# Values ahead of queries and keys, two tiles in one projection, and a new order of all engines' work

## The diff under test

1. `BATCHES` of the first attention goes from three batches to two: the queries and keys of tiles 0 and 1 are made by one set of matmuls, 185 columns wide, and their biases and masks are put on in one operation per half. Tile 2 stays by itself, and the second attention keeps three batches.
2. `values(0, 0)` stands ahead of the first keys, `values(0, 1)` ahead of the first scores, and `values(0, 2)` ahead of the second scores; `values_out` moves with them.
3. `spread_weights` issues one copy per call; seven of the first group's eight copies stand ahead of `send_values(1, 2)`, and the eighth behind it, where before all eight stood ahead.
4. The orders of TensorE, ScalarE and VectorE are laid anew, and the banks are given out anew. Nothing else of the arithmetic changes.

```diff
-BATCHES = (((0,), (1,), (2,)), ((0,), (1,), (2,)))
+BATCHES = (((0, 1), (2,)), ((0,), (1,), (2,)))
...
-            def spread_weights(k):
+            def spread_weights(k, e):
...
-                sp.wait_ge(c_sb, GROUPS[k][-1] + 1)
-                for e in range(E):
-                    sp.dma_start(cb[:, e, n0:n1], combT[e:P:E, n0:n1].unsqueeze(1).to_broadcast([P // E, E, n1 - n0])).then_inc(in_cb[k][e], 16)
+                if e == 0:
+                    sp.wait_ge(c_sb, GROUPS[k][-1] + 1)
+                sp.dma_start(cb[:, e, n0:n1], combT[e:P:E, n0:n1].unsqueeze(1).to_broadcast([P // E, E, n1 - n0])).then_inc(in_cb[k][e], 16)
...
             send_values(1, 1)
-            spread_weights(0)
+            spread_weights(0, 0)
...
+            spread_weights(0, 6)
             send_values(1, 2)
-            spread_weights(1)
+            spread_weights(0, 7)
+            spread_weights(1, 0)
...
```

TensorE, from the first keys to the end of the first attention:

```diff
+            values(0, 0)
             keys(0, 0)
-            values(0, 0)
             queries(0, 0)
-            keys(0, 1)
+            values(0, 1)
             turn_tokens(0, 2)
             scores(0, 0)
+            keys(0, 1)
+            values(0, 2)
+            scores(0, 1)
             queries(0, 1)
-            keys(0, 2)
-            queries(0, 2)
-            scores(0, 1)
             turn_probs(0, 0, 0)
             turn_probs(0, 0, 1)
-            values(0, 1)
-            values(0, 2)
             scores(0, 2)
-            attend(0, 0)
             turn_probs(0, 1, 0)
             turn_probs(0, 1, 1)
+            attend(0, 0)
             scores(0, 3)
+            turn_probs(0, 2, 0)
             turn_outputs(0, 0)
-            turn_probs(0, 2, 0)
             turn_probs(0, 2, 1)
             attend(0, 1)
             project(0)
+            turn_outputs(0, 1)
+            attend(0, 2)
             turn_probs(0, 3, 0)
-            attend(0, 2)
             turn_probs(0, 3, 1)
-            turn_outputs(0, 1)
             turn_outputs(0, 2)
+            turn_tokens(1, 0)
             attend(0, 3)
-            turn_tokens(1, 0)
             project(1)
```

More of the change, by code:

```diff
@@ L75 @@
 PIXELS = ((0, 1), (5, 6), (1, 7))
-STAT = (1, 1, 0)
+STAT = (1, 4, 0)
 EMBED = (0, 3, 1)
[L78 to L86, removed]
+OUTPUTS = ((6, 4, 5, 5), (7, 7, 5, 6))
+TURNED = ((6, 5, 5), (7, 4, 3))
+QUERIES = ((3, 3), (7, 7, 7))
+KEYS = ((4, 7), (6, 4, 6))
+VALUES = ((7, 6, 4), (3, 5, 3))
+PROBS = (((6, 5), (7, 4), (3, 5), (3, 6)), ((5, 4), (6, 5), (6, 5), (7, 5)))
+PROJECT = (7, 4, 3)
+WEIGHTS = (6, 5, 7)
+BACK = (6, 7, 5)
 def vit_layer(nc, a):
@@ L277, in _ @@
             send_values(1, 1)
-            spread_weights(0)
-            send_values(1, 2)
-            spread_weights(1)
+            spread_weights(0, 0)
+            spread_weights(0, 1)
+            spread_weights(0, 2)
+            spread_weights(0, 3)
+            spread_weights(0, 4)
+            spread_weights(0, 5)
+            spread_weights(0, 6)
+            send_values(1, 2)
+            spread_weights(0, 7)
+            spread_weights(1, 0)
+            spread_weights(1, 1)
+            spread_weights(1, 2)
+            spread_weights(1, 3)
+            spread_weights(1, 4)
+            spread_weights(1, 5)
+            spread_weights(1, 6)
+            spread_weights(1, 7)
             store(0)
@@ L474, in _ @@
             queries_out(0, 0)
+            values_out(0, 1)
             tokens_out(0, 2)
+            exps(0, 0)
+            values_out(0, 2)
             queries_out(0, 1)
-            exps(0, 0)
-            queries_out(0, 2)
             probs_out(0, 0, 0)
+            exps(0, 1)
             probs_out(0, 0, 1)
-            values_out(0, 1)
-            exps(0, 1)
-            values_out(0, 2)
             probs_out(0, 1, 0)
@@ L486, in _ @@
             exps(0, 2)
+            probs_out(0, 2, 0)
             outputs_out(0)
-            probs_out(0, 2, 0)
             probs_out(0, 2, 1)
             exps(0, 3)
+            outputs_out(1)
             probs_out(0, 3, 0)
             probs_out(0, 3, 1)
-            outputs_out(1)
             outputs_out(2)
             tokens_out(1, 0)
-            queries_out(1, 0)
+            values_out(1, 0)
             outputs_out(3)
@@ L499, in _ @@
             tokens_out(1, 1)
-            values_out(1, 0)
+            queries_out(1, 0)
+            values_out(1, 1)
             gate_exps(1)
-            values_out(1, 1)
             weights_out(0)
@@ L506, in _ @@
             weights_out(1)
+            exps(1, 0)
             queries_out(1, 2)
-            exps(1, 0)
-            gate_exps(2)
-            values_out(1, 2)
             probs_out(1, 0, 0)
             probs_out(1, 0, 1)
+            values_out(1, 2)
+            gate_exps(2)
+            weights_out(2)
             exps(1, 1)
@@ L515, in _ @@
             probs_out(1, 1, 1)
-            weights_out(2)
             exps(1, 2)
             probs_out(1, 2, 0)
+            exps(1, 3)
             probs_out(1, 2, 1)
-            exps(1, 3)
             probs_out(1, 3, 0)
@@ L729, in _ @@
             shift(1)
+            turn_stats(2)
             embed(2, 0)
-            turn_stats(2)
             embed(2, 1)
             turn_tokens(0, 0)
+            turn_tokens(0, 1)
             shift(2)
-            turn_tokens(0, 1)
+            values(0, 0)
             keys(0, 0)
-            values(0, 0)
             queries(0, 0)
-            keys(0, 1)
+            values(0, 1)
             turn_tokens(0, 2)
             scores(0, 0)
+            keys(0, 1)
+            values(0, 2)
+            scores(0, 1)
             queries(0, 1)
-            keys(0, 2)
-            queries(0, 2)
-            scores(0, 1)
             turn_probs(0, 0, 0)
             turn_probs(0, 0, 1)
-            values(0, 1)
-            values(0, 2)
             scores(0, 2)
-            attend(0, 0)
             turn_probs(0, 1, 0)
             turn_probs(0, 1, 1)
+            attend(0, 0)
             scores(0, 3)
+            turn_probs(0, 2, 0)
             turn_outputs(0, 0)
-            turn_probs(0, 2, 0)
             turn_probs(0, 2, 1)
@@ L759, in _ @@
             project(0)
+            turn_outputs(0, 1)
+            attend(0, 2)
             turn_probs(0, 3, 0)
-            attend(0, 2)
             turn_probs(0, 3, 1)
-            turn_outputs(0, 1)
             turn_outputs(0, 2)
+            turn_tokens(1, 0)
             attend(0, 3)
-            turn_tokens(1, 0)
             project(1)
             values(1, 0)
+            keys(1, 0)
+            turn_outputs(0, 3)
             queries(1, 0)
-            turn_outputs(0, 3)
-            keys(1, 0)
             turn_tokens(1, 1)
@@ L775, in _ @@
             keys(1, 1)
+            scores(1, 0)
             turn_weights(0)
             queries(1, 1)
-            scores(1, 0)
             turn_tokens(1, 2)
             turn_weights(1)
+            keys(1, 2)
             queries(1, 2)
             values(1, 2)
-            keys(1, 2)
-            scores(1, 1)
             turn_probs(1, 0, 0)
             turn_probs(1, 0, 1)
+            scores(1, 1)
+            attend(1, 0)
             experts(0, 0)
             offsets(0)
-            attend(1, 0)
+            experts(0, 1)
+            turn_weights(2)
+            experts(0, 2)
+            scores(1, 2)
             turn_probs(1, 1, 0)
             turn_probs(1, 1, 1)
[L792 to L796, removed]
+            turn_outputs(1, 0)
             experts(0, 3)
             experts(0, 4)
+            experts(0, 5)
+            turn_probs(1, 2, 0)
+            experts(0, 6)
             scores(1, 3)
-            turn_probs(1, 2, 0)
+            attend(1, 1)
+            experts(0, 7)
             turn_probs(1, 2, 1)
-            experts(0, 5)
+            experts(1, 0)
+            turn_probs(1, 3, 0)
             attend(1, 2)
-            experts(0, 6)
-            experts(0, 7)
-            turn_probs(1, 3, 0)
+            turn_back(0)
             turn_probs(1, 3, 1)
-            turn_outputs(1, 0)
-            experts(1, 0)
+            offsets(1)
+            experts(1, 1)
             attend(1, 3)
-            experts(1, 1)
             experts(1, 2)
             experts(1, 3)
-            turn_back(0)
             experts(1, 4)
             experts(1, 5)
-            experts(1, 6)
             turn_outputs(1, 1)
@@ L820, in _ @@
             turn_outputs(1, 3)
-            offsets(1)
+            experts(1, 6)
             experts(1, 7)
@@ L1036, in _ @@
             embed_stats(0)
-            gained(2)
             pixel_stats(2)
             centred(0)
+            gained(2)
             tokens(0)
@@ L1045, in _ @@
             centred(2)
+            tokens(2)
             spread_keys(0, 0)
-            tokens(2)
+            less_max(0, 0)
             spread_keys(0, 1)
-            less_max(0, 0)
-            spread_keys(0, 2)
             less_max(0, 1)
@@ L1073, in _ @@
             combine(1)
+            less_max(1, 0)
             spread_keys(1, 1)
```

(19 more changed lines are left out.)

## The program it belongs to

```
h  = LN(LN(patches) @ W_proj + b_proj); put cls token in front; h = h + pos_emb      # [64, 37, 256]
q, k, v = h @ Wq.T + bq, h @ Wk.T + bk, h @ Wv.T + bv                                # 16 heads of 16
h  = LN(h + softmax(q k^T / 4) v @ Wo.T + bo)
q, k, v = split(h @ W_qkv + b_qkv)
attn = softmax(q k^T / 4) v
gate = softmax(h @ W_gate + b_gate); combine = its two largest of 8, the rest 0
moe  = sum_e combine[e] * (h @ W_experts[e] + b_experts[e])
out  = LN(h + attn + moe)
```

## Where the time went without the edit

| | us |
|---|---|
| median of 3 runs | 96.5 (96.48 to 97.7) |
| the profiled execution's own time | 96.72 |
| span of its slowest core | 95.2 (all cores 92.2 to 95.2) |
| TensorE matmul busy, slowest core | 83.4 (88%) |
| VectorE busy | 57.6 (60%) |
| ScalarE busy | 27.1 (28%) |
| GpSimd busy | 16.8 (18%) |

### Its profile

How to read it: one execution, slowest core, us unless ns; L and a number is a source line. 1 busy time by engine, 2 the same in 40 slices (tenths; PEclk the granted TensorE clock), 3 DMA queues, 4 the chain that set the end, 5 groups by cost and what they waited for, 6 DMA issues and landing times.

```text
span 95.2 us, 2570 instructions; the slowest of 8 cores (92.2 to 95.2 us)
## 1 busy us (share of the span) xinstructions
PE 83.4 (88%) x822; PEld 69.0 (72%) x822; DVE 57.6 (60%) x150; ACT 27.1 (28%) x83; POOL 16.8 (18%) x37
## 2 busy tenths in 40 slices
PE   2969989999999983989999968979999999999910
PEld 2556757778898763677878947868988999999700
DVE  3871558638598374244257879498959875413780
ACT  1520042023355667015107144643113413000000
POOL 5923065743200000020011024000000000002040
PEclk9999999999999999555589999999999999999995
DMA  1899999998110122210000122454223300000103
GB/s 22 258 186 263 257 323 363 378 296 306 60 48 0 32 61 71 88 29 0 0 0 0 44 73 78 115 146 100 69 69 96 79 24 0 7 0 0 38 0 96
DMA packets 7007, 9.70 MB, mean 102 GB/s; under 512 B 2193, under 2 KB 5682, under 8 KB 6866
## 3 DMA queue, kind: packets, MB, share of 16 engines
q1 hardware_dynamic: 6848, 9.45, 34.6%
q10 hardware_dynamic: 146, 0.08, 0.4%
HBM read 6.34 MB, written 0.31 MB: 70 GB/s over the span
## 4 chain that ended last, share of the span: by engine, by line
PE 62%; SPq 12%; issue 8%; DVE 7%; DMA 4%; POOL 1%; ACT 1%; POOLq 1%; DVEq 1%; ACTq 0%
PE ps L694 18%; SPq L242 12%; PE ps L569 11%; PE ps L600 6%; PE ps L656 6%; PE ps L644 5%; PE ps L538 4%; PE ps L632 3%; DMA cb<-combT 2%; DMA vbd<-vrow 2%; PE ps L579 2%; PE ps L675 2%; PE ps L618 2%; PE ps L548 1%; PE ps L665 1%
## 5 line engine op out<-in xcount | busy, mean ns | idle before, releaser
L694 PE MATMUL ps<-xw,we 128*128 128x185 f32 (+1 forms) x128 | 19.1, 301 | 0.7 <-DVE xw L985 0.7
L694 PEld LDWEIGHTS ps<-xw,we 128*128 128x128 f32 x128 | 17.4, 191 | 1.1 <-issue 1.1
L341 POOL TENSOR_TENSOR rstd<-mv,half 111x1 f32<-111x1 f32 (+1 forms) x6 | 3.3, 548 | 61.0 <-DVE mv L1018 31.3
L569 PE MATMUL ps<-wp,xT 128*111 128x256 f32 (+1 forms) x36 | 10.7, 451 | 0.8 <-DVE xT L849 0.8
L436 ACT ACTIVATE pT<-ps 101x296 f32<-101x296 f32 x16 | 6.2, 417 | 14.2 <-PE ps L644 14.2
L569 PEld LDWEIGHTS ps<-wp,xT 128*111 128x111 f32 (+1 forms) x36 | 7.1, 208 | 3.4 <-issue 1.3
L656 PE MATMUL ps<-vbd,pT 101*37 101x34 f32 x256 | 7.2, 217 | 1.9 <-DMA vbd<-vrow 1.8
L656 PEld LDWEIGHTS ps<-vbd,pT 101*37 101x37 f32 x256 | 6.3, 132 | 3.5 <-issue 3.4
L644 PE MATMUL ps<-cst,prob 101*101 101x101 f32 x64 | 8.5, 277 | 0.0
L644 PEld LDWEIGHTS ps<-cst,prob 101*101 101x101 f32 x64 | 7.3, 183 | 1.2 <-issue 0.9
L896 DVE SCALAR_TENSOR_TENSOR kz<-ps,cst 128x444 f32<-128x444 f32 (+1 forms) x12 | 7.0, 623 | 1.5 <-PE ps L600 1.3
(11 more groups left out here) (91 smaller groups left out, 109.2 us busy)
## 6 DMA issues: line engine op xcount, KB each, us to landing
we<-in_we SPq DMA_DIRECT2D x1, 2048.0 KB, 15.9
vbd<-vrow SPq DMA_DIRECT2D x32, 51.0 KB, 2.0
wb<-in_wb SPq DMA_DIRECT2D x1, 776.0 KB, 11.8
wp<-in_wp SPq DMA_DIRECT2D x3, 256.0 KB, 5.4
wa<-in_wa SPq DMA_DIRECT2D x1, 768.0 KB, 11.1
cb<-combT SPq DMA_DIRECT2D x8, 92.5 KB, 2.2
xr<-in_xr SPq DMA_DIRECT2D x2, 336.0 KB, 7.8
cb<-combT SPq DMA_DIRECT2D x8, 55.5 KB, 2.0
```

What stands on the lines that cost most here:

```text
L569: last = pe.matmul(bank(b)[0:XW[t], 0:D], xT[t][:, f, :], wp[:, f, :], start=(f == 0), stop=(f == FC - 1))
L694: last = pe.matmul(bank(SUM[k][c])[:, 0:n1 - n0], we[:, i, e * D + c * P:e * D + (c + 1) * P], xw[:, e, i, n0:n1], start=(e == 0 and i == ...
```

## Timing with the edit

Change in run time: -5.2%.

The changed kernel takes 91.24 us (median of 4 runs, 90.98 to 92.28), the kernel before beside it 96.56 us. The ratio is 0.9477 with a 95% interval of 0.9349 to 0.9604: 5.3 us less, clearly faster. Medians are over all runs, while the ratios leave out runs in which one die's cores show a lower clock than usual, so the two can differ a little.

What follows compares the result with a forecast made beforehand. The first attention, about 31 to 48 us, was taken as the bound, with TensorE's waits for the values' copies and half clock behind them; 1.8 + 0.6 - 0.4 + 0.5 = 2.5 us, from 96.5 to 94.0 us, range 91.4 to 96.7 us.

Steps and rivals of the forecast that it cites:

- The waits for the copies: First attention: TensorE's waits of 1.44 us at the second attend and 0.38 us at the third go, 1.8 us gained.
- The relief of the clock: First attention, 42 to 48 us: less idle TensorE eases the half clock; some 3 us possible on core 4, 0.5 us taken.
- The merged batch: First attention's projections: 1.2 us less TensorE work, half counted (0.6 us); first scores about 1 us later, charged 0.4 us.
- The order from the second layer on: From the second attention on: TensorE is nearly always busy, so the new order was put at zero.
- The strongest way to lose: Before the residual and second layer's tokens: freed time becomes TensorE idle, lower clock lasts or returns, 98.5 us; slower chance 0.07.
- the values 3 to 4 us earlier: First attention: values of tiles 1 and 2 made some 3 to 4 us earlier, so copies should land before they are wanted.

## Looking back

### Why the prediction had the side and the cause right and the size too small

The main cause of the measured outcome is that the values of tiles 1 and 2 are now copied before the second and third attend of the first attention want them. The kernel before with that alone changed took 91.75 us beside 96.31 us, 4.6 us less. The changed kernel with that alone undone took 97.08 us beside 96.31 us: all of its gain was lost, though this kernel has two new waits, of 1.09 us ahead of the first scores and 0.96 us ahead of the second, that are not the copies'. The changed kernel itself took 91.24 us beside 96.56 us.

The forecast was 94.0 us with a range from 91.4 to 96.7 us: 2.5 us of gain, where 5.3 us came. The 91.24 us lie just past the range's lower end; the ratio of 0.9477 on the 96.5 us that the forecast started from gives 91.45 us, just inside. The forecast said faster and named the right cause; the sizes of its terms were off. Point by point:

- *The waits for the copies, put at 1.8 us, are worth 2.1 to 2.8 us.* This term was mis-sized. The sum of 1.44 and 0.38 us was read on core 4, where TensorE was already at half clock behind the first wait; its slower work (a projection of 1.98 us, 1.09 us at full clock) had eaten up most of the second wait. On core 3 of the same execution, at full clock there, the waits were 1.20 and 1.64 us, 2.8 us in all. The runs agree: with the copies late and the clock held up by constant matmuls in both waits the kernel took 94.56 us, with the copies early 91.75 us. Inside the attention, from its first projection to the projection of the second tile, the first of these takes 23.14 to 23.92 us on its eight cores, the second 21.07 to 21.09 us.
- *The relief of the clock, put at 0.5 of a possible 3 us, is worth about 2.0 us (0.8 to 3.4 us).* This term was mis-sized too. The forecast cut it down because the slowest of eight cores counts and the softmax chain leaves gaps. With five constant matmuls in the two waits, and no other work moved, all eight cores kept a granted clock of 1.00 from 36 to 48 us and the time fell from 96.55 to 94.56 us; the gap of 0.46 us ahead of the last scores, which the softmax chain leaves, was there too and did not bring the clock down. With only the first of the two waits filled, five of eight cores still fell behind the second, of 1.74 us where it was read. That the slowest core counts did come true in part: in the changed kernel's profiled execution seven cores have 1.00 from 42 to 48 us, and the eighth, which fell, ends last. The Trainium skill, page "TensorE: Matmul & The Clock Gate", section "What's actually happening", has two levels, one for a busy and one for an idle engine. The trace agrees on the levels, with windows of 1.00 and 0.50 and nothing lower, but core 4 of the kernel before stayed at the lower one from 42 to 48 us with TensorE busy for 5.91 of the 6 us.
- *The merged batch, put at 0.6 us less 0.4 us, is worth nothing.* This step failed. Its matmuls do cost what was said, 2.67 us for 16 records of 185 columns. The first scores do come 1.0 us later, 4.85 to 4.88 us behind the first projection, where it was 3.85 us before. But the wide keys, on which VectorE works 1.88 us, are little of the reason while values stand in between: three batches with early values have 4.66 to 4.67 us, so some 0.8 us of the delay is that of the values put ahead. At the last scores the merged batch is ahead of those three batches, by 0.1 to 0.5 us, and at the projection of the second tile it is behind (21.15 to 21.49 us against 21.07 to 21.09 us). TensorE is busy for 5.19 to 5.33 us of the window from 36 to 42 us, where it is busy for 5.51 or 5.52 us with three batches: the time saved on the projections turned into waiting. The changed kernel with three batches took 90.93 us.
- *The order from the second layer on, put at zero.* The kernel with everything new but the merged batch took 90.93 us, the one with only the values early 91.75 us; the changed kernel took 91.24 us, the one with its first attention and the old rest 93.44 us. Neither difference is clear of the runs' spread. Both have the same sign, so zero was probably too low; the size is open, and the split of `spread_weights` was not tried by itself.
- *The strongest way to lose, that the time set free becomes idle time and the lower clock comes a second time.* It did not happen in the median. A trace of it stays: the slowest core of the changed kernel fell to half clock at about 41.6 us, behind gaps of only 0.32, 0.16 and 0.16 us, has a granted clock of 0.73 from 42 to 48 us and ends 1.1 us behind the next slowest.

The kernels can be lined up so that each step changes one thing: 96.55 us with late copies, 94.56 us with the clock held, 91.75 us with the copies early, 90.93 us with the new late order as well, 91.24 us with the merged batch on top. The first two steps, 4.8 us together, are the cause that is shown; the last two are inside the runs' spread.

The forecast had the values 3 to 4 us earlier. On cores that begin the first projection at 21.1 us, ScalarE takes over those of tile 1 at 25.70 us, where it was 31.03 us, and those of tile 2 at 29.23 us, where it was 32.07 us: 5.3 and 2.8 us. Both moves matter, because SyncE issues the copies one by one, about 0.6 us apart, twelve for two tiles. In the kernel before the values of tile 2 lay ready at 32.50 us, but the first of their copies was issued at 36.32 us, behind the six of tile 1. The last takes 1.98 us from issue to landing, as the chain of waits has it (start and length, up to the third attend):

```profile
36.32 0.50 SPq L242
36.87 0.58 SPq L242
...
38.77 0.59 SPq L242
39.40 1.98 DMA vbd<-vrow
```

The Trainium skill, page "DMA: Bandwidth & Descriptors", section "Anatomy of one DMA — SWDGE (gpsimd) path", puts a DMA's fixed cost at about 2 us, for those that GpSimd issues; here SyncE issues, and the landing time agrees.

### What to carry to other kernels

A wait that is followed by a lower clock costs twice: here about 2.0 us for the clock beside 2.1 to 2.8 us for the wait. Read it on a core whose clock stayed up: on the core that fell, the slow work hides the next wait, and the sum of the idle times is too small. To price the clock apart from the wait, fill the wait, every long one of that stretch, with work that is thrown away, and leave all else where it is.

Work whose product travels by copies with a fixed delay belongs ahead of other work of the same engine that has slack, and there it fills the time of that other work's chain. The early values delay the first scores by 0.8 us and the last ones by 0.5 us, and bring the projection of the second tile forward by 2.1 us or more.

Times of two executions can be set side by side only from a common point: here the cores of one execution begin the same projection up to 1.8 us apart.

### What the runs showed of the hardware

With the same program and almost the same waits, cores of one execution take different ways. In the kernel before, core 7 waited 0.97 and 1.66 us for the copies and kept 1.00 from 42 to 48 us, while core 4 waited 1.44 us and had 0.50 there; core 0 waited 1.81 us, kept 1.00 to 42 us, waited 1.71 us and had 0.72 behind it. Idle stretches of 1.0 to 1.8 us are thus no sure fall, but a chance of one on each of eight cores, and the time is that of the unluckiest. Nor is a long stretch the only way: the changed kernel's core 2 fell behind gaps of 0.32 us and less, while core 3, with the same three gaps, kept 1.00. What brings the clock down there is open. With no long stretch left in the first attention, the profiled execution of the kernel with the values early alone had mean clocks of 0.989 and above on all cores.
